# Second attention per pair of heads, routing per batch, last Fourier slots beside the attention's steps

## The chip, the cores and the metric

The kernel runs on one core of one Trainium2 chip. The time is the device time of one execution in microseconds (us). The engines work beside one another, each through its own list in order, and meet at semaphores: TensorE (PE; its weight loads are PEld), VectorE (DVE), ScalarE (ACT), GpSimd (POOL) and SyncE (SP), which issues nearly all DMAs. PE writes to PSUM, which has 8 banks of 128 partitions x 512 float32; DVE and ACT read PSUM, POOL reads and writes SBUF alone.

## The reference

Eight batches (B) of 64 channels x 256 positions (L) go through two layers. All sums are float32.

```python
h = conv1d(x)                                  # 64 -> 128 channels, 9 taps, to (8, 256, 128)
h = h + fourier_attention(layernorm(h))        # 8 heads of 16; score = prod_d sin(q-k)/(q-k), to the 4th power
h = h + expert(layernorm(h))                   # one of 16 experts per batch, chosen by the batch's mean
n = layernorm(h)
q, k, v = n @ Wq.T, n @ Wk.T, n @ Wv.T         # 8 heads of 64
h = h + (softmax(q @ k.T / 8) @ v) @ Wo.T + n  # the second attention; its residual is n
m = layernorm(h)
w = top-2 softmax of (m @ gate_w + gate_b)     # per position, 8 experts
h = h + sum_e w[e] * (relu(m @ w1[e] + b1[e]) @ w2[e] + b2[e])
```

## The kernel before, in words

**Fourier slots.** The 64 heads of the Fourier attention (8 per batch) are worked off in 128 half-head slots `u` (`NUNIT`); the loops at L669 (ACT), L939 (DVE) and L1292 (PE) run from -4 to 147 (`NSLOT`). In a slot PE fills four pairs of PSUM banks (`fill`, L1275), ACT and DVE multiply sines and differences together (L642, L923, L930). POOL ends a head in `quotient` (L454 to L479), some 17 us long. `side(u, place)` puts the small steps of the next batch (convolution, layernorm, projections) and of the batch before (division, projection, routing and expert of layer 0) between them. Slots 128 to 147 hold only what the last heads and the last batch still need: `attend` (L1287), `divide_o`, `project_o`, `gate`, `load_expert` on SP, `expert`, `add_expert`, and `last_stats` (L868), the moments for the next layernorm.

**Second attention.** When all batches are through, `ln_math` (L201) makes mean and 1/std for all 16 tiles, ACT helping with a square root. PE then runs `pe_batch` (L1393) for each batch: 16 steps m, each one head and one half of the queries:

- `logits` (L1351): q (64 rows x 128 columns, the weights) against k (256 columns), one matmul; the heads lie at rows 0 to 63 or 64 to 127 in turn;
- `maxima` (L988, DVE), exponentials with their sum (L720, ACT), `turn_prob` (L1358): two transposes, `copy_pt` (L994, DVE);
- `values` (L1369): the transposed probabilities are the weights (128 x 128), v with 64 columns streams, two matmuls.

Between the steps of a batch stand its other works and those of the next batch: `turn_norm1` (L1250), six `project_in` (L1336, L1340: 2 x 256 or 1 x 512 columns), `norm_o` (division by the sum, DVE), `turn_o1` (L1380, four transposes) with a copy on ACT, and `project_out` (L1390, four matmuls), each of the last three twice per batch.

**Routing and experts.** After the last batch come `add_wo`, `ln_math` again, `normalise`, transposes and router logits for all batches (L1432 to L1445), 18 steps of top-2 (L1079 to L1099) and the first `pad_weights`. Then 4 groups of two batches go through 8 experts each (`experts`, L1484): `hidden` (L1470, two matmuls of 512 columns), a ReLU on ACT (L755), `second` (L1479, eight matmuls), four multiply-adds on DVE (L1124). One DMA (L369) writes all of h at the end.

An f32 matmul stands as two records on PE and two on PEld (L1351: 128 matmuls, 256 records); a transpose as one.

Of the kernel before, what the change touches and what calls it, by code (L numbers as in the profile page):

```python
# [15 lines left out]
P = 128  # L16
# [33 lines left out]
NG = 4  # L50

# [9 lines left out]
def build(nc, x, conv_w, conv_b, w_qk, w_v, w_proj, b_proj, param_r, gate0_w, gate0_b, exp0_w, exp0_b,  # L61
          wq1, wk1, wv1, wo1, gate1_w, gate1_b, w1, b1, w2, b2, q_rows, ident_in, out):
    with ExitStack() as ctx:
# [39 lines left out]
        stats = sb("stats", [P, NT, 6])  # L103
        ln = sb("ln", [P, 10, NT])
        mean, rstd = ln[:, 0, :], ln[:, 1, :]
        norm = [sb(f"norm{i}", [P, C]) for i in range(4)]
        norm_t = [sb(f"norm_t{i}", [P, L]) for i in range(2)]
# [8 lines left out]
        agg = {k: sb("agg_" + k, [P, 2, 2]) for k in ("in", "ffn")}  # L116
        bst = {k: sb("bst_" + k, [P, 2, 6]) for k in ("in", "ffn")}
        lnw = {k: sb("lnw_" + k, [P, 8, 2]) for k in ("in", "ffn")}
        nrm = {k: sb("nrm_" + k, [P, 2, C]) for k in ("in", "o", "ffn")}
        nrm_t = {k: sb("nrm_t_" + k, [P, L]) for k in ("in", "o", "ffn")}  # L120


        magic_col = sb("magic_col", [P, 2])
        arg = [sb(f"arg{s}", [P, 2, L]) for s in range(2)]
        turns = sb("turns", [P, 2, L])
        left = [sb(f"left{s}", [P, 2, L]) for s in range(2)]
# [12 lines left out]
        num_f = sb("num_f", [P, 2, L])  # L139
        den_f = sb("den_f", [P, 2, L])  # L140
        num_x = sb("num_x", [P, 2, L])
        den_pair = sb("den_pair", [P, L])
        rec_pair = sb("rec_pair", [P, L])
        ratio = sb("ratio", [P, 2, L])
# [16 lines left out]
        q1, k1 = ([t[:, z, :].rearrange("p (a t) -> p a t", a=4) for z in range(2)] for t in num)  # L161
        v1 = [den[0][:, z, :].rearrange("p (a t) -> p a t", a=2) for z in range(2)]
        all_t = den[1][:, :, :].rearrange("p a n -> p (a n)")
        o1 = eight[:, 0, 0, :]
        o1_t = eight[:, 0, 1, :].rearrange("p (a t) -> p a t", a=4)
        route = eight[:, 1].rearrange("p a n -> p (a n)").rearrange("p (i t e) -> p i t e", i=8, t=NT)
        neg_max = sb("neg_max", [P, 16])
        row_sum = sb("row_sum", [P, 16])
        row_rec = sb("row_rec", [P, 16])
        prob = [sb(f"prob{i}", [P, L]) for i in range(2)]  # L170
        prob_t = [sb(f"prob_t{i}", [P, 2, P]) for i in range(2)]
# [12 lines left out]
        stats_done = sem("stats_done"); ln_chain = sem("ln_chain"); ln_var = sem("ln_var"); ln_std = sem("ln_std")  # L184
        v_set = sem("v_set")
        bst_made = {k: sem("bst_made_" + k) for k in ("in", "ffn")}
        agg_made = {k: sem("agg_made_" + k) for k in ("in", "ffn")}
        ln_step = {k: sem("ln_step_" + k) for k in ("in", "ffn")}
        ln_ready = {k: sem("ln_ready_" + k) for k in ("in", "ffn")}
        nrm_made = {k: sem("nrm_made_" + k) for k in ("in", "o", "ffn")}  # L190
        nrm_turned = {k: sem("nrm_turned_" + k) for k in ("in", "o", "ffn")}
        nrm_t_made = {k: sem("nrm_t_made_" + k) for k in ("in", "o", "ffn")}
# [6 lines left out]
        LNC = [0]  # L199

        def ln_math(dve, nth):  # L201

            def step(ins):
                LNC[0] += 1
                ins.then_inc(ln_chain, 1)
                dve.wait_ge(ln_chain, LNC[0])
            dve.wait_ge(stats_done, NT * (nth + 1))
            me, m2e, mo, m2o = stats[:, :, 1], stats[:, :, 2], stats[:, :, 4], stats[:, :, 5]
            s, d, d2, v, v2, var, sd, y, t = (ln[:, i, :] for i in (2, 3, 4, 5, 6, 7, 8, 9, 2))
            nc.vector.tensor_tensor(s, me, mo, ALU.add)  # L210
            nc.vector.tensor_tensor(d, me, mo, ALU.subtract)
            step(nc.vector.tensor_tensor(v, m2e, m2o, ALU.add))
            nc.vector.tensor_scalar(mean, s, 0.5, None, ALU.mult)
            nc.vector.tensor_tensor(d2, d, d, ALU.mult)
            step(nc.vector.tensor_scalar(v2, v, 1.0 / C, LN_EPS, ALU.mult, ALU.add))
            nc.vector.scalar_tensor_tensor(var, d2, 0.25, v2, ALU.mult, ALU.add).then_inc(ln_var, 1)
            dve.wait_ge(ln_std, nth + 1)
            step(nc.vector.reciprocal(y, sd))

            step(nc.vector.tensor_tensor(t, y, y, ALU.mult))  # L220
            step(nc.vector.tensor_tensor(t, t, var, ALU.mult))
            step(nc.vector.tensor_scalar(t, t, -0.5, 1.5, ALU.mult, ALU.add))
            step(nc.vector.tensor_tensor(rstd, y, t, ALU.mult))

        def ln_sqrt(act, nth):
            act.wait_ge(ln_var, nth + 1)
            nc.scalar.activation(ln[:, 8, :], ln[:, 7, :], ACT.Sqrt).then_inc(ln_std, 1)


        class Turn:  # L230
            def __init__(self, name):
                self.norm_ready = sem(name + "_norm_ready")
                self.norm_used = sem(name + "_norm_used")
                self.turned = sem(name + "_turned")
                self.copied = sem(name + "_copied")
                self.t_used = sem(name + "_t_used")

        t7, t8 = (Turn(f"t{n}") for n in (7, 8))

# [16 lines left out]
        y_taken = sem("y_taken")  # L256
        p_done = sem("p_done"); p_act = sem("p_act"); p_dve = sem("p_dve")
        s_done = sem("s_done"); s_max = sem("s_max"); s_exp = sem("s_exp")
        pt_done = sem("pt_done"); pt_copied = sem("pt_copied"); pv_done = sem("pv_done"); o_norm = sem("o_norm")
        rr = sem("rr"); ot_done = sem("ot_done"); ot_copied = sem("ot_copied"); wo_done = sem("wo_done"); wo_sum = sem("wo_sum")  # L260
        h_add = sem("h_add")
        l_done = sem("l_done"); l_taken = sem("l_taken"); r_iota = sem("r_iota"); r_chain = sem("r_chain"); r_exp = sem("r_exp")
        wp_ready = sem("wp_ready"); wp_turned = sem("wp_turned"); wp_copied = sem("wp_copied")
        b2_done = sem("b2_done"); h_done = sem("h_done"); hid_ready = sem("hid_ready")
        e_done = sem("e_done"); e_sum = sem("e_sum"); out_done = sem("out_done"); wp_zero = sem("wp_zero")

        def wait(eng, s, value):

            if not isinstance(value, int) or value > 0:
                eng.wait_ge(s, value)  # L270

# [4 lines left out]
        def _(sp):  # L276
# [91 lines left out]
            sp.wait_ge(e_sum, 1)  # L368
            sp.dma_start(out.rearrange("b (u p) c -> p (b u) c", p=P), h[:, :, :]).then_inc(out_done, 16)  # L369
            sp.wait_ge(out_done, 16)  # L370

        @block.gpsimd
        def _(pool):
# [44 lines left out]
            def third_piece(b, s):  # L418
# [3 lines left out]
                nc.gpsimd.tensor_tensor(piece[s][2][:, :, :], left[s][:, :, :], piece[s][1][:, :, :],  # L422
                                        ALU.subtract).then_inc(piece_made[s][2], 1)

            def side(u):
                ahead, step = (u + 4) // UB + 1, (u + 4) % UB
                if 0 < ahead < B:
                    if step == 4:
# [9 lines left out]
                if 0 <= behind < B:  # L438
                    if step == 10:
                        layer_scale("ffn", behind)  # L440
# [1102 lines left out]
```

## Time and profile before

| | us |
|---|---|
| median of 3 runs (lowest to highest) | 1631.89 (1629.59 to 1631.97) |
| the profiled execution's own time | 1632.1 |
| its span, first to last instruction | 1630.3 |
| busy PE / DVE / ACT / POOL | 1173.8 / 1255.2 / 1007.7 / 1042.7 |
| last product of the Fourier slots (L923) ends | 1162.3 |
| second attention's first projection (L1336) starts | 1207.45 |
| last `project_out` (L1390) starts | 1471.4 |
| first `hidden` (L1470) / last multiply-add (L1124) starts | 1494.3 / 1624.4 |

The page cuts the span into 40 slices of 40.8 us: Fourier slots up to slice 28, their tail in slice 29, the second attention in 30 to 35, routing in 36, experts in 37 to 39. The windows of one view cut at the stages' ends are read for what each stage has to do; the timeline of a stage shows the order of its steps.

### The profile page before, as it was taken

The page shows a single profiled execution, that of the slowest core. Times are in us where ns is not written, and L with a number is a line of the kernel's source. Part 1 is how long each engine was busy: PE and PEld are TensorE (multiplying, and loading weights), DVE is VectorE, ACT ScalarE, POOL GpSimd, SP SyncE. Part 2 cuts the span into 40 slices and gives each one's busy share as a digit, 9 for nine tenths or more (in the row PEclk, how much of TensorE's full clock was granted, in tenths as well). Part 3 has the DMA queues.
Part 4 walks back from the last instruction along what each step waited for, and adds up shares of the span by engine and source line. Part 5 has one row for each costly group of instructions (what it writes and reads, how often), then busy time and mean ns, then how long its engine had stood idle before and what let it go on. Part 6 is the DMA issues. An engine that isn't in the chain of part 4 may idle for free.

```text
span 1630.3 us, 18750 instructions
## 1 busy us (share of the span) xinstructions
PE 1173.8 (72%) x5140; PEld 589.5 (36%) x5140; DVE 1255.2 (77%) x1690; ACT 1007.7 (62%) x1462; POOL 1042.7 (64%) x757
## 2 busy tenths in 40 slices
PE   4557666766766676676667666666459999996998
PEld 3113222322322232232223222222236666764776
DVE  0898999889889988988998899999524556554332
ACT  2777777677777777777776777777423333332332
POOL 3599999989989998998999899899900000000000
PEclk9999999999999999999999999999997999995999
DMA  2300000000000000000000000000000000000000
GB/s 65 92 18 15 8 6 22 15 6 18 16 8 5 22 15 6 15 17 8 6 19 15 6 15 18 7 8 0 2 2 1 1 0 0 0 1 1 1 0 26
DMA packets 29019, 20.66 MB, mean 13 GB/s; under 512 B 6524, under 2 KB 25574, under 8 KB 28934
## 3 DMA queue, kind: packets, MB, share of 16 engines
q1 hardware_dynamic: 28358, 19.43, 4.5%
q8 instruction: 33, 0.54, 0.1%
q14 instruction: 52, 0.43, 0.1%
q10 hardware_dynamic: 576, 0.26, 0.1%
HBM read 12.33 MB, written 7.34 MB: 12 GB/s over the span
## 4 chain that ended last, share of the span: by engine, by line
PE 43%; DVE 26%; issue 19%; ACT 6%; POOL 5%; SPq 1%; DMA 0%; DVEq 0%; ACTq 0%; POOLq 0%
DVE num L923 15%; PE pair L1275 10%; DVE rec_pair L937 5%; PE pair L1351 5%; PE pair L1479 4%; PE pair L1287 4%; PE pair L1470 3%; PE pair L1369 3%; PE pair L1358 3%; ACT den L629 2%; PE pair L1156 2%; PE pair L1336 2%; DVE den L930 2%; ACT pair L642 2%; PE pair L1390 1%
## 5 line engine op out<-in xcount | busy, mean ns | idle before, releaser
L1275 PE MATMUL pair<-q_op,k_op 10*128 10x512 bf16 x2048 | 534.4, 603 | 387.2 <-DVE num L923 312.7
L930 DVE SCALAR_TENSOR_TENSOR den<-pair,den 128x1024 f32<-128x1024 f32 x384 | 462.0, 1218 | 59.3 <-PE pair L1275 56.3
L642 ACT ACTIVATE pair<-pair 128x1024 f32<-128x1024 f32 x384 | 381.3, 1006 | 139.1 <-PE pair L1275 138.1
L923 DVE SCALAR_TENSOR_TENSOR num<-pair,num 128x1024 f32<-128x1024 f32 x384 | 443.2, 1200 | 25.5 <-ACT pair L642 25.5
L1275 PEld LDWEIGHTS pair<-q_op,k_op 10*128 10x128 bf16 x2048 | 97.3, 100 | 745.7 <-DVE num L923 429.0
L629 ACT ACTIVATE den<-pair 128x1024 f32<-128x1024 f32 x128 | 131.1, 1024 | 129.7 <-PE pair L1275 129.7
L466 POOL TENSOR_TENSOR eight<-eight 128x1024 f32<-128x1024 f32 x64 | 150.3, 2348 | 69.2 <-ACT eight L648 69.2
L444 POOL TENSOR_TENSOR eight<-den 128x1024 f32<-128x1024 f32 x64 | 150.8, 2357 | 9.4 <-DVE den L930 9.4
L444 POOL TENSOR_TENSOR eight<-num 128x1024 f32<-128x1024 f32 x64 | 154.4, 2413 | 2.0 <-DVE num L923 2.0
L475 POOL TENSOR_TENSOR eight<-eight 128x1024 f32<-128x1024 f32 x64 | 150.7, 2355 | 0.0
L1287 PEld LDWEIGHTS pair<-v_ext,weight 128*128 128x128 f32 x512 | 118.6, 322 | 73.4 <-issue 60.7
L636 ACT ACTIVATE num<-pair 128x1024 f32<-128x1024 f32 x128 | 131.1, 1024 | 18.7 <-PE pair L1275 10.7
L1287 PE MATMUL pair<-v_ext,weight 128*128 128x17 f32 x512 | 132.2, 380 | 12.0 <-ACT weight L661 12.0
L720 ACT ACTIVATE prob<-pair,neg_max 128x256 f32<-128x256 f32 x128 | 60.7, 474 | 129.0 <-DVE neg_max L988 128.5
L937 DVE RECIPROCAL rec_pair<-den_pair 128x128 f32<-128x128 f32 x128 | 120.7, 943 | 5.2 <-POOL den_pair L473 5.1
L988 DVE TENSOR_REDUCE neg_max<-pair 128x1 f32<-128x256 f32 x128 | 54.1, 423 | 89.5 <-PE pair L1351 88.8
L1124 DVE SCALAR_TENSOR_TENSOR h<-pair,eight,h 128x128 f32 (+1 forms) x128 | 36.3, 345 | 82.1 <-PE pair L1479 81.8
L755 ACT ACTIVATE hid<-pair,b_sb 128x512 f32<-128x512 f32 x64 | 44.0, 687 | 79.7 <-PE pair L1470 76.9
L1351 PE MATMUL pair<-num 64*128 64x256 f32 x256 | 92.1, 443 | 0.9 <-DVE den L984 0.9
L444 POOL TENSOR_TENSOR den_f<-eight 128x512 f32<-128x512 f32 x64 | 81.7, 1277 | 5.0
L451 POOL TENSOR_TENSOR ratio<-num_x,rec_pair 128x512 f32<-128x512 f32 x64 | 81.3, 1270 | 5.0
L479 POOL TENSOR_TENSOR num_x<-num_f,den_f 128x512 f32<-128x512 f32 x64 | 81.3, 1270 | 5.0
(190 smaller groups left out, 1667.3 us busy)
## 6 DMA issues: line engine op xcount, KB each, us to landing
k_op<-k_pieces SPq DMA_DIRECT2D x256, 12.0 KB
q_op<-q_pieces SPq DMA_DIRECT2D x256, 12.0 KB
q_pieces<-piece SPq DMA_DIRECT2D x48, 64.0 KB, 1.5
k_pieces<-piece SPq DMA_DIRECT2D x48, 64.0 KB, 1.6
xs<-in_x SPq DMA_DIRECT2D x16, 64.0 KB, 2.9
w_sb<-in_w SPq DMA_DIRECT2D x1, 1024.0 KB
out<-h SPq DMA_DIRECT2D x1, 1024.0 KB, 5.1
q_op<-in_q_rows SPq DMA_DIRECT2D x16, 40.0 KB
```

The lines of the kernel that those rows point to most:

```text
L444: return nc.gpsimd.tensor_tensor(dst, src[:, :, 0:n], src[:, :, n:2 * n], ALU.mult)
L466: nc.gpsimd.tensor_tensor(den8, den8, scale_f, ALU.mult).then_inc(den_scaled, 1)
L475: nc.gpsimd.tensor_tensor(num8, num8, scale_f, ALU.mult).then_inc(num_scaled, 1)
L629: nc.scalar.activation(den[u // 2 % 2][:, u % 2, :], pair[PAIR["d0"]][:, :], ACT.Copy, scale=LANE_SCALE).then_inc(act_done["d0"], 1)
L636: nc.scalar.activation(num[u // 2 % 2][:, u % 2, :], pair[PAIR["n0"]][:, :], ACT.Sin).then_inc(act_done["n0"], 1)
L642: nc.scalar.activation(a[:, :], a[:, :], ACT.Sin).then_inc(act_done[c], 1)
L923: nc.vector.scalar_tensor_tensor(n, pair[PAIR[c]][:, :], scale, n, ALU.mult, ALU.mult).then_inc(taken[c], 1)
L930: nc.vector.scalar_tensor_tensor(d, pair[PAIR[c]][:, :], 1.0, d, ALU.mult, ALU.mult).then_inc(taken[c], 1)
L937: nc.vector.reciprocal(rec_pair[:, cols], den_pair[:, cols]).then_inc(rec_done, 1)
L1275: mm = nc.tensor.matmul(a[:, t * 512:(t + 1) * 512], k_op[j][r:r + ROWS, lane, par * P:(par + 1) * P], q_op[j][r:r + ROWS, :, lane, :], st ...
L1287: mm = nc.tensor.matmul(bank[ATTEND][:, t * (DH + 1):(t + 1) * (DH + 1)], weight4[i % 2][:, kt, t * P:(t + 1) * P], v_ext[:, i, kt, :], st ...
L1351: nc.tensor.matmul(bank[4 + m % 2][:, 0:L], q1[z][r:r + D1, g // 2, u * P:(u + 1) * P], k1[z][r:r + D1, g // 2, :], start=True, stop=True) ...
```

## The change

**Second attention.** The unit is a pair of heads `p` (32 of them, `NPAIR`). `logits(p)` makes four matmuls, the two heads in turn, each head into its own PSUM bank (three banks in rotation). Maxima are taken for two query halves at once (2 x 512 elements), the four exponentials stay, POOL divides the probabilities by their sums (`share_out`) before they are transposed (8 transposes into two banks, copied by ACT and DVE). In `values` v is now the weights (64 columns) and the transposed probabilities stream (256 columns); head 0 writes partitions 0 to 63, head 1 partitions 64 to 127 of one bank, so that the output comes out already transposed: `norm_o`, `turn_o1` and `copy_o1` are gone, and `keep_o1` copies 256 columns per pair.

**Ticks.** Loops with a step of a batch become 64 unrolled ticks: tick t < 32 does `logits(t)`, `turn_prob(t-2)`, `values(t-3)`; ticks 32 to 63 do an expert each (32 of them). Layernorm "at" and "mo", their turns, `project_in`, `project_out`, router logits and top-2 (`choose`, per two batches) stand at fixed ticks of each batch's four. `values`, the turns, `project_out` and the router logits share one bank (SIDE). The layernorms use DVE's `bn_aggr` and POOL's `layer_scale` (8 small instructions), as the first layer does; `ln_math` and ACT's square root are gone.

**Fourier slots.** Each engine runs slots -4 to 127 as before; slots 128 to 147 run one after each of the ticks 0 to 19. The first batch's layernorm, turn, and projections, and the second's layernorm, move into the side places of slots 111 to 126. Batch 7 uses another bank (ATTEND) for its late steps. `last_stats` is gone. POOL goes through all 64 `quotient`s before its first tick.

**Output.** Four DMAs of a quarter each, as groups finish.

```diff
-            def logits(b, z, m):
-                wait(pe, s_exp, b * 16 + (m - 1))
-                nc.tensor.matmul(bank[4 + m % 2][:, 0:L], q1[z][r:r + D1, g // 2, u * P:(u + 1) * P],
-                                 k1[z][r:r + D1, g // 2, :], start=True, stop=True).then_inc(s_done, 1)
+            def logits(p):
...
+                wait(pe, s_exp, 2 * p - 1)
+                for u in range(2):
+                    for e in range(2):
+                        r = slice(D1 * e, D1 * e + D1)
+                        mm = nc.tensor.matmul(bank[(2 * p + e) % 3][:, u * L:(u + 1) * L], q1[z][r, a, u * P:(u + 1) * P],
+                                              k1[z][r, a, :], start=True, stop=True)
...
-                    mm = nc.tensor.matmul(o_ps[:, g * D1:(g + 1) * D1], prob_t[m % 2][:, a, :],
-                                          v1[z][:, a, g * D1:(g + 1) * D1], start=(a == 0), stop=(a == 1))
+                for kt in range(2):
+                    for e in range(2):
+                        g = 2 * a + e
+                        mm = nc.tensor.matmul(bank[SIDE][D1 * e:D1 * e + D1, 0:L], v1[b % 2][:, kt, g * D1:(g + 1) * D1],
+                                              prob_t[p % 2][:, e, kt * L:(kt + 1) * L], start=(kt == 0), stop=(kt == 1))
...
+            def share_out(p):
+                pool.wait_ge(rec1_made, p + 1)
+                a = prob[p % 3].rearrange("p e u k -> p (e u) k")
+                nc.gpsimd.tensor_tensor(a, a, row_rec[:, p % 4, :].unsqueeze(2).to_broadcast([P, 4, L]),
+                                        ALU.mult).then_inc(p_norm, 1)
...
+            def tick(t):                                  # PE
+                a, k = t % 4, t - NPAIR
+                if t < NPAIR:
+                    logits(t)
+                if k == 0:
+                    for n in range(2):
+                        hidden(n)
+                if 0 <= k < NG * E1 - 1:
+                    hidden(2 * k + 2)
...
+                if 0 <= t - 2 < NPAIR:
+                    turn_prob(t - 2)
+                if 0 <= t - 3 < NPAIR:
+                    values(t - 3)
...
+                if 0 <= k < NG * E1 - 1:
+                    hidden(2 * k + 3)
...
+                if k >= 0:
+                    second(k)
...
+            for u in range(-4, NUNIT):                    # PE, DVE and ACT alike
+                slot(u)
+            for t in range(NTICK):
+                tick(t)
+                if NUNIT + t < NSLOT:
+                    slot(NUNIT + t)
...
-            sp.wait_ge(e_sum, 1)
-            sp.dma_start(out.rearrange("b (u p) c -> p (b u) c", p=P), h[:, :, :]).then_inc(out_done, 16)
+            for g in range(NG):
+                sp.wait_ge(y_added, 4 * E1 * (g + 1))
+                sp.dma_start(rows[:, 4 * g:4 * g + 4, :], h[:, 4 * g:4 * g + 4, :]).then_inc(out_done, 16)
```

## Rows read from the trace of the kernel before

**Rows 1.** The page's slices: TensorE's granted clock in tenths.

```profile
PEclk9999999999999999999999999999997999995999
```

**Rows 2.** Windows by stage: busy us (records) of PE, PEld, DVE, ACT, POOL; granted clock.

```profile
400.00:1160.00 760.00, 503.49 (x1988) 196.44 (x1988) 707.80 (x735) 568.03 (x709) 694.15 (x490) 1.00 0.04 11
1162.00:1206.00 44.00, 16.26 (x56) 12.29 (x56) 9.95 (x41) 9.60 (x20) 20.07 (x20) 1.00 0.01 3
1206.00:1241.00 35.00, 32.25 (x97) 21.45 (x98) 11.47 (x29) 9.37 (x25) 0.00 (x0) 0.67 0.00 1
1241.00:1474.00 233.00, 228.51 (x1296) 158.51 (x1294) 134.88 (x355) 91.54 (x282) 0.00 (x0) 0.99 0.00 0
1474.00:1509.00 35.00, 25.07 (x82) 17.31 (x83) 14.58 (x58) 9.05 (x22) 0.00 (x0) 0.57 0.00 1
1509.00:1625.00 116.00, 114.53 (x644) 82.27 (x642) 38.97 (x137) 41.24 (x60) 0.00 (x0) 1.00 0.00 0
```

**Rows 3.** Timeline of POOL, last head: start us, us, what; from L466 it never stops.

```profile
1168.45 2.33 POOL L466 TENSOR_TENSOR eight<-eight 128x1024 f32<-128x1024 f32 x1
...
1177.87 1.26 POOL L479 TENSOR_TENSOR num_x<-num_f,den_f 128x512 f32<-128x512 f32 x1
```

**Rows 4.** Timeline of PE, one step m of the second attention and the next's start.

```profile
1256.87 0.70 PE L1351 MATMUL pair<-num 64*128 64x256 f32 x2
1257.50 0.44 PE L1358 MATMUL pair<-ident,prob 128*128 128x128 f32 x2
1257.77 0.56 PE L1369 MATMUL pair<-den,prob_t 128*128 128x64 f32 x4
1258.26 0.70 PE L1351 MATMUL pair<-num 64*128 64x256 f32 x2
```

**Rows 5.** Timeline of both, steps with added work: the logits that open them.

```profile
1264.72 0.70 PE L1351 MATMUL pair<-num 64*128 64x256 f32 x2
...
1267.92 0.70 PE L1351 MATMUL pair<-num 64*128 64x256 f32 x2
...
1270.23 0.70 PE L1351 MATMUL pair<-num 64*128 64x256 f32 x2
...
1272.54 0.70 PE L1351 MATMUL pair<-num 64*128 64x256 f32 x2
```

**Rows 6.** Timeline of PE in a Fourier slot: four fills in four row groups.

```profile
1142.01 0.61 PE L1275 MATMUL pair<-q_op,k_op 10*128 10x512 bf16 x4 [0.44 <-ACT num L636]
```

**Rows 7.** Groups of instructions from 1206 on: DVE and ACT; busy us, mean ns.

```profile
L720 ACT ACTIVATE prob<-pair,neg_max 128x256 f32<-128x256 f32 x128 | 60.7, 474 | 129.0 <-DVE neg_max L988 128.5 <-PE pair L1358 0.5
L988 DVE TENSOR_REDUCE neg_max<-pair 128x1 f32<-128x256 f32 x128 | 54.1, 423 | 89.5 <-PE pair L1351 88.8 <-issue 0.2
L984 DVE COPY den<-pair 128x512 f32<-128x512 f32 x8 | 5.5, 682 | 1.2 <-PE pair L1340 1.2
```

**Rows 8.** The page's groups: POOL's product of 128 x 1024.

```profile
L466 POOL TENSOR_TENSOR eight<-eight 128x1024 f32<-128x1024 f32 x64 | 150.3, 2348 | 69.2 <-ACT eight L648 69.2
```

**Rows 9.** Timeline of POOL, one `layer_scale`: first and last of its 8 instructions.

```profile
1190.53 0.20 POOL L397 TENSOR_TENSOR lnw_ffn<-agg_ffn,eps_col 128x2 f32<-128x2 f32 x1 [10.06 <-DVE agg_ffn L794]
...
1192.86 0.22 POOL L410 TENSOR_SCALAR lnw_ffn<-lnw_ffn 128x2 f32<-128x2 f32 x1
```

**Rows 10.** Two lines' weight loads, 128 x 128 f32: ns min/median/max, first and last.

```profile
L1287 PEld LDWEIGHTS pair<-v_ext,weight x512: 286/333/338, 95.1 to 1183.4; 128*128 128x128 f32 x171
L1369 PEld LDWEIGHTS pair<-den,prob_t x512: 186/192/337, 1219.6 to 1467.6; 128*128 128x128 f32 x171
```

**Rows 11.** Chain of waits, experts: the same `hidden` in two groups in succession.

```profile
1527.05 1.91 PE pair L1470 x4
...
1557.62 1.91 PE pair L1470 x4
```

**Rows 12.** DMA issues: KB each, us from issue to landing.

```profile
xs<-in_x SPq DMA_DIRECT2D x16, 64.0 KB, 2.9
out<-h SPq DMA_DIRECT2D x1, 1024.0 KB, 5.1
```

More of the change, by code:

```diff
@@ L50 @@
 NG = 4
+NPAIR = B * H1 // 2
+NTICK = NPAIR + NG * E1
 CHUNKS = ["d0", "n0", "dA", "nA", "dB", "nB", "dC", "nC"]
@@ new lines, in add_expert1 @@
+            def add_expert1(k):
+                g, e = k // E1, k % E1
+                dve.wait_ge(e_done, k + 1)
+                if e == 0:
+                    dve.wait_ge(b2_added, g + 1)
+                else:
+                    dve.wait_ge(y_added, 4 * k)
+                for t in range(4):
+                    n = 4 * g + t
+                    nc.vector.scalar_tensor_tensor(h[:, n, :], bank[(3, 6)[k % 2]][:, t * C:(t + 1) * C], WT[:, n, e:e + 1],
+                                                   h[:, n, :], ALU.mult, ALU.add).then_inc(y_added, 1)
@@ L1145, in _ @@
+            for u in range(-4, NUNIT):
+                slot(u)
+            for t in range(NTICK):
+                tick(t)
+                if NUNIT + t < NSLOT:
+                    slot(NUNIT + t)
         @block.tensor
@@ L1417, in _ @@
-            turn_norm1(0)
-            for n in range(6):
-                project_in(0, 0, n)
-            logits(0, 0, 0)
-            pe_batch(0, 0, True, False)
-            with pe.Fori(0, B // 2 - 1) as it:
-                for z in range(2):
-                    pe_batch(it * 2 + (z + 1), 1 - z, False, False)
-            pe_batch(B - 1, 1, False, True)
-            values(B - 1, 1, 15)
-            turn_o1(2 * B - 1, B, False)
-            project_out(2 * B - 1, B, False)
-            pe.sem_inc(t8.norm_used, 4)
@@ new lines, in project_out @@
+            def project_out(b):
+                pe.wait_ge(o1_kept, 4 * b + 4)
+                pe.wait_ge(o1_kept, min(4 * b + 6, NPAIR))
+                if b == B - 1:
+                    pe.wait_ge(nrm_t_made["mo"], B - 2)
+                for u in range(2):
+                    for a in range(4):
+                        mm = nc.tensor.matmul(bank[SIDE][:, u * C:(u + 1) * C], o1[b % 2][:, a, u * P:(u + 1) * P],
+                                              wo1_sb[:, a, :], start=(a == 0), stop=(a == 3))
+                mm.then_inc(wo_done, 1)
@@ L1482, in second @@
                 mm.then_inc(e_done, 1)
-            def experts(g, last):
-                for e in range(E1):
-                    if e + 1 < E1:
-                        hidden(g, e + 1)
-                    elif not last:
-                        hidden(g + 1, 0)
-                    if e == 6 and not last:
-                        biases(g + 1, 1)
-                    second(g, e)
-                    if not last:
-                        if e == 3:
-                            turn_weights(g + 1)
-                        if e >= 5:
-                            biases(g + 1, (0, 2, 3)[e - 5])
```

885 lines of the change are left out of this document (449 added, 436 removed).

## The prediction

> **What bounds the kernel now.** I read the windows by stage first [rows 2]: the span falls into stages with different limits. In the Fourier slots DVE is busy 707.80 of 760 us, POOL 694.15, PE 503.49: DVE sets the pace and the change leaves its products alone. In the tail, 1162 to 1206, nobody is: 44 us with PE busy 16, POOL 20, one chain of small steps. In the second attention, 1241 to 1474, PE is busy 228.51 of 233 us, DVE 134.88, ACT 91.54, POOL nothing: PE's order of instructions is the bound. Routing, 1474 to 1509, is a chain again, at a granted clock of 0.57. The experts, 1509 to 1625, are PE's (114.53 of 116). So the change touches 468 of the 1630 us, and what it can win lies in three places: the tail, the routing, and PE's time per step of the second attention. Then I read PE's timeline of single steps, since a busy PE says nothing of what its time goes to [rows 4 and 5].
>
> **What a step costs PE now.** One step m takes 1258.26 - 1256.87 = 1.39 us: logits 0.63, two transposes 0.27, values 0.49 [rows 4]. Steps with project_in take 1270.23 - 1267.92 and 1272.54 - 1270.23 = 2.31, so one project_in costs 0.92. It has 512 columns in four records, so a record of 256 columns costs 0.23 [rows 5]. The step with project_out and project_in takes 3.20, so four matmuls of project_out cost 3.20 - 1.39 - 0.92 = 0.89. Logits are two records of 256, 0.46; their 0.63 holds 0.17 more, which I put down to going from the full array to 64 rows and back.
>
> **The change, part by part.**
>
> *Logits.* Four matmuls, 8 records of 0.23. Beside one another or not? In the Fourier slots four fills, each in its own 32 rows, all start within a time of 0.61 for the four, which is one record's length [rows 6]: matmuls in different rows run side by side. The two heads lie in different rows and write different banks. But PE starts in order and each head has two records: the second head's first goes beside the first head's second, and so on. 8 records then fill 5 places: 5 x 0.23 = 1.15 us, against 8 x 0.23 = 1.84 with none side by side. No row shows it for f32; I take 1.15, the nearest row, and keep 1.84.
>
> *Transposes.* Eight at 0.27 / 2: 1.08 us.
>
> *Values.* Four matmuls, again 8 records of 256 columns, in two halves of the columns: 1.15 or 1.84. No row shows matmuls in different columns; by rows 6, which are nearest, 1.15. The Trainium skill (TensorEngine Tiling (Array Packing), Key Properties) says that tiles in rows as in columns work independently, and, against this change, that going from one division of the array to another drains it. The trace agrees as to rows, with the 0.61 for four fills and the 0.17 in the logits; of columns it shows nothing. By the first half alone the tick below is 3.38, by the second with its drains 3.89.
>
> *Changes of the array.* Per tick three (rows, full, columns) at 0.17: 0.51.
>
> *Sum per tick:* 1.15 + 1.08 + 1.15 + 0.51 = 3.89 us for what now takes four steps, 5.56; with nothing side by side 5.27. For 32 ticks 124.5 us.
>
> *Per batch:* six project_in 5.52, project_out 8 matmuls 1.78, two turns of two transposes 0.54, router logits two small matmuls 0.4 (estimate: four records like those of values, 0.49 less the change). 8.2, for eight batches 65.9. `turn_o1` is gone.
>
> *Already done when the steady run begins:* project_in of batch 0 (5.5, in Fourier slots), first of batch 1 (0.9), logits 0 to 2 and two turns (4): 10.4 less. So 124.5 + 65.9 - 10.4 = 180 us of PE for the second attention and the routing.
>
> *The other engines per tick.* DVE: two maxima and one copy of 512 (0.68 each, by L984), reciprocals 0.2, a copy of 256 (0.42): 2.7, and per batch some 6 for copies, moments and top-2: 4.2 per tick. ACT: four exponentials of 0.47, a copy of about 0.6 and per batch 4.5: 3.6. POOL: one product of 128 x 1024, 2.35, and per batch two scalings of 1192.86 + 0.22 - 1190.53 = 2.6 and an add of 0.7: 3.8 [rows 7 to 9]. PE: 3.89 + 8.2 / 4 = 5.9. So PE stays the bound with a third of room, and division on POOL is hidden: the probabilities of pair t-1 are shared out in tick t and turned in t+1. If POOL's product took twice its row (a broadcast along the inner axis has no row), POOL would be at 6.2 per tick, level with PE.
>
> *Waits added.* `values`, turns, project_out and router logits hand one bank round: each tick has one hand-over in which PE waits for ACT's or DVE's copy while project_in, turn_prob and `second` stand queued behind. DVE does two maxima (1.4) ahead of `add_wo` and `keep_logits`; PE has 2 to 3 us of transposes and projections ahead of `values`. And DVE's `keep_second` waits for the end of PE's tick, with `keep_o1` behind it, which the next turn and project_out wait for, after logits of 1.3. I take 0.3 us per tick, 9 us; from 0 to 1.3, which is the sum of two copies (0.68 + 0.42) and a little.
>
> *The start.* POOL must finish `quotient(63)` before its first share_out. It works without a stop from 1168.45 to 1177.87 + 1.26 = 1179.1 [rows 3], since ACT's near-reciprocal comes behind the exponentials of tick 0 but POOL has its two folds to do meanwhile. Plus 2.35: turn_prob(0) can start at 1181.5. Ticks 0 to 2 lie before it. To that come the "at" steps in slots 111 to 126: six project_in at the lower clock (about 1.8 each) and a few DVE copies, in slots that have no next batch to prepare: 4 us (from 0, as many side steps as other batches have, to 11, all of it on the path). Steady run from 1186.
>
> *The clock.* The page's slices show 9 up to slice 29 [rows 1], but a weight load of L1287 takes 333 ns in all Fourier slots, and L1369's, of the same shape, 192 at a granted 0.99 and up to 337 in the stretch at half [rows 10]: TensorE is at its lower level (1.2 GHz) through the Fourier slots. It came to the upper level (2.4 GHz) for good only at 1241, after 35 us at 0.67 in which PE was busy 32 [rows 2]. Now the dense run begins at 1186. I take 10 us at the lower level, worth 5 (0 to 18: the 35 us at 0.67 again, half of it lost, 17.5). Routing's 35 us at 0.57 are gone, since there is no gap before the experts.
>
> *The tail's steps* cost PE 6 us (16.26 busy at the lower level, less what falls before 1186) and have a tick each, 5.9 us, which is more than any link of their chain needs; SP's two expert loads have two ticks.
>
> *The end of attention:* 1186 + 180 + 6 + 9 + 5 = 1386.
>
> *Experts.* Same matmuls: a group takes 1557.62 - 1527.05 = 30.57 us [rows 11], four 122.3; PE-bound, POOL not needed. 1508.3. Loop branches go, unrolled code comes; I cost both at nothing, since PE is busy 114.53 of 116.
>
> *Output.* Last multiply-adds 1.2. Then a quarter of h: between 2.9 (64 KB) and 5.1 (1024 KB) [rows 12]; I take 3.5, and 0.4 to issue it. 1513.4.
>
> The profiled execution took 1632.1 for a span of 1630.3, so 1.8 comes on top: 1515. It lies 0.2 from the median, 1631.89, which needs no correction. Told by stage: tail 44 to 24, attention 268 to 200 (with the routing's 35 inside), experts 116 to 122, end 5.5 to 4.
>
> **Rivals.**
>
> *Only rows run side by side.* Values in columns go one by one: 0.69 x 32 = 22 more, of which a few us of waits are covered: 1533. For it: no row shows columns.
>
> *Neither.* 44 more, waits covered (9): 1550. For it: all rows with two at once are bf16, one record each. Against: the fills differ in nothing else.
>
> *Hand-overs bind.* Each tick waits 1.3 us instead of 0.3: 32 more, 1547. For it: four users of one bank and DVE's order. Against: PE has 2 to 3 us of other work between.
>
> *Fewer stalls.* No waits, no time lost at the lower clock, records packed closer: 1495.
>
> *TensorE stays at its lower level (slower than before).* PE's 180 + 6 us take double: 1186 + 372 + 9 + 122.3 + 4.9 + 1.8 = 1696. It decides from the point where 117 of those 186 us are lost, that is, when two thirds of the attention run at 1.2 GHz. For it: from 1217 to 1241 PE was nearly always busy and still granted half. Against: once up, the same steps kept 0.99 for 233 us, and the new tick streams 256 columns per record in values, where it now streams 64.
>
> *It doesn't overlap as it says.* Were the tail waited for link by link before the first ticks, 20 us would come back: 1535, inside the range.
>
> **How the numbers follow.** Forecast 0.48; only rows 0.20; neither 0.11; hand-overs (and the tail's) 0.13; fewer stalls 0.05; lower clock 0.03. The cases up to hand-overs and neither give 1495 to 1550; the unknown terms (clock 0 to 18, start 0 to 11, waits) add some 10: 1485 to 1562 holds 8 in 10. A time within 0.2%, 3 us, is no change that can be told; only the last rival, or a part of it, ends there or beyond: faster 0.96, same 0.01, slower 0.03.
>
> **What would show it.** Logits: the two heads' records starting 0 apart and 0.23 apart in turn; 1.15 from first to last. Values likewise, in columns; if their records start 0.21 or more apart throughout, the first rival holds. Ticks: 5.9 to 6.2 us between logits of successive pairs, PE busy over 90% from 1190 on. POOL: first share_out at about 1179 to 1183, then idle a third. The granted clock up before 1200 and not down again until the end. DVE's idle time ended by PE, not PE's by DVE. The prediction is wrong if PE waits for POOL or for `keep_o1` in most ticks, or if the windows of the attention show a clock under 0.9.

## The result, and the profile after

The changed kernel takes 1492.69 us (median of 4 runs, 1491.89 to 1493.81) against 1631.93 (1629.59 to 1633.79): a ratio of 0.9161, 95% interval 0.9136 to 0.9185. The forecast was 1515, the range 1485 to 1562. So the sign and the range held, and the kernel is 22 us faster than forecast. Its profiled execution took 1492.08, for a span of 1490.3.

The page's slices of the changed kernel, PE's busy tenths and the granted clock, to set beside [rows 1]:

```profile
PE   4565766667676767676766676666677699999998
...
PEclk9999999999999999999999999999999999999999
```

Nine in every slice: the two dips of before (slices 29 to 30 and 35 to 36) are gone. The row also reads nine in the Fourier slots, where TensorE is at its lower level [rows 10]; the last section comes back to that. Next the windows by stage, for [rows 2]: end of the Fourier slots, start of the ticks, ticks 3 to 31, the mixed end of the attention, the experts.

```profile
1165.00:1184.00 19.00, 13.42 (x48) 9.42 (x48) 9.08 (x23) 11.42 (x35) 18.41 (x12) 1.00 0.01 4
1184.00:1196.00 12.00, 9.42 (x37) 7.82 (x38) 4.01 (x7) 2.79 (x8) 7.14 (x12) 1.00 0.00 0
1196.00:1349.00 153.00, 148.46 (x985) 100.30 (x984) 96.36 (x253) 92.45 (x318) 80.57 (x124) 1.00 0.01 2
1349.00:1390.00 41.00, 38.77 (x236) 27.84 (x237) 17.09 (x66) 12.80 (x25) 9.02 (x26) 1.00 0.00 1
1390.00:1485.00 95.00, 92.71 (x520) 65.93 (x521) 35.55 (x142) 35.21 (x56) 0.00 (x0) 1.00 0.03 9
```

From 1196 to 1349 PE is busy 148.46 of 153 us, so it stands still for 4.5, while POOL (80.57), DVE (96.36) and ACT (92.45) have a third or more to spare. PE bounds the attention, as before and as predicted. Where the 140 us of span went, by marks of both traces:

| stretch | before, us | after, us | difference |
|---|---|---|---|
| to the end of the last Fourier product | 1162.3 | 1167.7 | +5.3 |
| from there to the steady run (first projection; first `turn_prob`) | 45.1 | 18.9 | -26.2 |
| attention, routing and experts, to the last multiply-adds' start | 417.0 | 299.8 | -117.2 |
| from there to the end of the span | 5.9 | 3.9 | -2.0 |

The third row holds most of it. PE's timeline of one tick, for [rows 4] (start us, us, line, shape, records):

```profile
1262.11 1.13 PE L1388 MATMUL pair<-prep 64*128 64x256 f32 x8
1263.38 0.41 PE L1198 MATMUL pair<-ident,nrm_at 128*128 128x128 f32 x2
1263.63 1.02 PE L1308 MATMUL pair<-wv_sb,at_t 128*128 128x512 f32 x2
1264.49 1.04 PE L1402 MATMUL pair<-ident,num 128*128 128x128 f32 x8
1265.46 1.08 PE L1429 MATMUL pair<-den 128*64 128x256 f32 x8
1266.47 1.13 PE L1308 MATMUL pair<-wv_sb,at_t 128*128 128x512 f32 x2
1267.53 1.13 PE L1388 MATMUL pair<-prep 64*128 64x256 f32 x8
```

From start to next start: logits 1.27 us (to L1198), transposes 0.97 (L1402 to L1429), values 1.01 (L1429 to L1308). That is 3.25 us for what took four steps of 1.39, 5.56, before. With the projections and turns between them this tick is 5.42 (1267.53 - 1262.11); from the logits of pair 3 (1191.70) to those of pair 31 (1345.52) 28 ticks average 5.49. Over the ticks 4 to 31 transposes and values keep to their 0.97 and 1.01 but for a few, while the logits take 1.06 in 14 of 28 ticks and 1.16 to 1.83 in the others, all of them with a turn (L1198) or a `project_out` (L1442) behind. In all 14 that operation starts 0.10 to 0.15 us behind the end of DVE's `keep_o1` (L1015), which it waits for; in the tick above, L1198 at 1263.38 behind this:

```profile
1262.83 0.41 DVE L1015 COPY eight<-pair 128x256 f32<-128x256 f32 x1
```

The mean of the logits over the 28 ticks is 1.24. The starts of single records, read from the same trace, explain the three numbers:

```
logits     1262.109 1262.115 | 1262.429 1262.435 | 1262.645 1262.651 | 1262.860 1262.867   next operation 1263.385
transposes 1264.490 1264.600 1264.709 1264.818 1264.927 1265.036 1265.145 1265.255         next operation 1265.457
values     1265.457 1265.464 | 1265.724 1265.730 | 1265.940 1265.946 | 1266.155 1266.162   next operation 1266.471
```

The records of the two heads start 6 to 7 ns apart, in pairs, in the logits (64 rows each) and in the values (64 columns each): 8 records in 4 places. A place is 0.216 us; behind the first one the next follows at 0.32 (logits) and 0.267 (values).

### The profile page after: what moved, and what is told of

It reads as the page before. It is cut to its first block, busy times and chain, and to the rows that moved or that the text cites. A ratio compares the mean times of both kernels' runs of the same rounds, so it can differ in the third digit from the quotient of the medians.

```text
span 1490.3 us, 17307 instructions
## 1 busy us (share of the span) xinstructions
PE 1070.7 (72%) x4820; PEld 514.7 (35%) x4820; DVE 1209.7 (81%) x1560; ACT 1004.6 (67%) x1499; POOL 1140.7 (77%) x925
## 4 chain that ended last, share of the span: by engine, by line
PE 38%; DVE 27%; issue 20%; ACT 7%; POOL 6%; SPq 1%; DVEq 0%; DMA 0%; POOLq 0%; ACTq 0%
DVE num L949 17%; PE pair L1332 11%; DVE rec_pair L963 6%; PE pair L1494 4%; PE pair L1482 4%; PE pair L1344 4%; PE pair L1174 3%; ACT den L647 2%; DVE den L956 2%; PE pair L1304 2%; PE pair L1429 2%; PE pair L1402 2%; ACT pair L660 2%; PE pair L1388 1%; POOL eight L441 1%
## 5 line engine op out<-in xcount | busy, mean ns | idle before, releaser
L647 ACT ACTIVATE den<-pair 128x1024 f32<-128x1024 f32 x128 | 131.1, 1024 | 124.9 <-PE pair L1332 124.9
L441 POOL TENSOR_TENSOR eight<-eight 128x1024 f32<-128x1024 f32 x64 | 150.4, 2349 | 68.8 <-ACT eight L666 68.6
L419 POOL TENSOR_TENSOR head<-eight 128x512 f32<-128x512 f32 x128 | 162.8, 1272 | 10.0
L1107 DVE SCALAR_TENSOR_TENSOR h<-pair,eight,h 128x128 f32<-128x128 f32 x128 | 36.0, 344 | 74.9 <-PE pair L1494 74.9
L454 POOL TENSOR_TENSOR head<-head 128x512 f32<-128x512 f32 x64 | 81.3, 1270 | 5.0
L426 POOL TENSOR_TENSOR head<-head,rec_pair 128x512 f32<-128x512 f32 x64 | 81.3, 1271 | 4.9
L469 POOL TENSOR_TENSOR num<-num,row_rec 128x1024 f32<-128x1024 f32 x21 | 39.8, 1895 | 48.3 <-DVE row_rec L996 48.3
L666 ACT ACTIVATE eight<-eight,recip_col 128x1024 uint32<-128x1024 int32 x64 | 72.9, 1139 | 0.0
L1482 PE MATMUL pair<-head,w_sb 128*128 128x512 f32 x128 | 63.2, 604 | 4.1 <-ACT hid L737 4.1
```

The lines of the kernel that those rows point to most:

```text
L419: return nc.gpsimd.tensor_tensor(dst, src[:, :, 0:n], src[:, :, n:2 * n], ALU.mult)
L441: nc.gpsimd.tensor_tensor(den8, den8, scale_f, ALU.mult).then_inc(den_scaled, 1)
L647: nc.scalar.activation(den[u // 2 % 2][:, u % 2, :], pair[PAIR["d0"]][:, :], ACT.Copy, scale=LANE_SCALE).then_inc(act_done["d0"], 1)
L1482: nc.tensor.matmul(bank[n % 3][:, :], w1_sb[:, m // 2, m % 2 * P:(m % 2 + 1) * P], all_t[:, g * 512:(g + 1) * 512], start=True, stop=True) ...
```

## The experiments

Within one group of runs the changed kernel was run again and gave 1489.57 (1489.05 to 1491.8; e0_after), under what I expected. Its profile beside the first one shows where the 3 us lie: the steady run begins at 1186.6 in both, but the lower level of the clock ends sooner.

> The changed kernel itself, as the base for the small differences of this call: 1492.7 +- 1.5.

PE's timeline of the changed kernel, first profile:

```profile
1177.19 2.08 PE L1388 MATMUL pair<-prep 64*128 64x256 f32 x8
1179.20 2.08 PE L1304 MATMUL pair<-at_t,wq_sb 128*128 128x256 f32 x4
1186.58 1.97 PE L1402 MATMUL pair<-ident,den 128*128 128x128 f32 x8 [5.30 <-POOL den L469]
1188.34 1.91 PE L1304 MATMUL pair<-at_t,wk_sb 128*128 128x256 f32 x4
...
1193.71 1.94 PE L1304 MATMUL pair<-at_t,wq_sb 128*128 128x256 f32 x4
1195.49 1.04 PE L1402 MATMUL pair<-ident,num 128*128 128x128 f32 x8
```

and of its second run, e0_after:

```profile
1188.32 1.91 PE L1304 MATMUL pair<-at_t,wk_sb 128*128 128x256 f32 x4
1190.02 1.05 PE L1344 MATMUL pair<-v_ext,weight 128*128 128x17 f32 x8
1191.00 1.13 PE L1388 MATMUL pair<-prep 64*128 64x256 f32 x8
1192.07 1.13 PE L1304 MATMUL pair<-at_t,wq_sb 128*128 128x256 f32 x4
```

The eight transposes take 1.97 us at the lower level and 1.04 at the upper; the upper one begins at 1195.4 in the first, at 1190.2 in the second. The 5 us more at half speed are worth 2.6, and the spans differ by 2.7 (1490.3 and 1487.6). So two runs of the same program differ by nearly 3 us through this alone, and smaller differences are not read below.

**Does the order of the two heads matter?** The prediction let PE start in order, which gave 5 places for 8 records. e1_rows writes the logits head by head, e2_cols the values, e3_both both.

```diff
-                for u in range(2):
-                    for e in range(2):
+                for e in range(2):
+                    for u in range(2):
```

(for e2_cols the same with `kt` in place of `u`)

> The changed kernel, with the four logits matmuls of a pair in the order head 0, head 0, head 1, head 1 instead of head by head in turn. Theory (heads in different rows run side by side, and only neighbours in the order do): the 8 records need 6 places of 0.21 us instead of 4, 0.43 us per tick; 32 ticks, of which PE idles 0.16 each in the changed kernel, so 9 to 14 us slower: 1502 to 1507. Rival 1 (PE pulls the other head's matmul forward, order does not matter): 1492.7 +- 2. Rival 2 (with a head on its own nothing runs side by side): 0.85 x 32 = 27 us, 1515 to 1520.

> The changed kernel, with the four values matmuls of a pair in the order head 0, head 0, head 1, head 1. Theory (heads in different columns of the array run side by side as those in rows do): 6 places of 0.21 us instead of 4, 0.43 us per tick, 9 to 14 us slower: 1502 to 1507. Rival (the trace's equal starts in values are not real concurrency, or order does not matter): 1492.7 +- 2.

> Both orders of the two experiments before, in one kernel. If PE is the bound in each tick, the two costs add: 2 x 14 less little, 1515 to 1521; if either is covered by waits for other engines, less than the sum. Rival (one of the two is all there is): as that one alone.

1489.81, 1490.79 and 1489.97 us; ratios 0.9136 (0.9116 to 0.9156), 0.914 (0.9119 to 0.916) and 0.9137 (0.9117 to 0.9158): no difference from the changed kernel (1489.57 in e0_after, of another group). My theory fell. In e1_rows' trace the records start in pairs as before, 13 ns apart instead of 7: the second head's first record starts beside the first head's first, ahead of the first head's second matmul, which comes earlier in the program. That the pairs are of different heads shows in the semaphore that the last record of each head raises: in program order these would be the 4th and the 8th record, in the trace they are the 7th and the 8th, the last pair. The Trainium skill (TensorE: Matmul & The Clock Gate, Part 3, The mechanism) says that matmuls start and end in program order ("strict FIFO, no reordering"). For two heads in different rows, and in e2_cols in different columns, these rows disagree with it as to the start, and the measurement decides.

But these runs can't show what running side by side is worth, since they don't undo it; equal starts might even be only how the trace writes the records.

**What is side by side worth?** e9_rows_apart makes the second head's logits wait until the first's have ended; e10_cols_apart does that with the values. e11_rows_wait and e12_cols_wait have the wait alone, behind all four matmuls.

```diff
 e9_rows_apart (logits)
-                for u in range(2):
-                    for e in range(2):
+                for e in range(2):
+                    if e == 1:
+                        pe.wait_ge(s_done, 2 * p + 1)
+                    for u in range(2):
 e10_cols_apart (values)
-                for kt in range(2):
-                    for e in range(2):
+                for e in range(2):
+                    if e == 1:
+                        pe.wait_ge(pv_done, 2 * p + 1)
+                    for kt in range(2):
 e11_rows_wait (behind logits)
+                pe.wait_ge(s_done, 2 * p + 2)
 e12_cols_wait (behind values)
+                pe.wait_ge(pv_done, 2 * p + 2)
```

> The second head's two logits matmuls wait until the first head's have ended. Theory (tiles in different rows have their own queues and run side by side, in whatever order the program gives them): 8 records then fill 8 places of 0.21 us instead of 4, 0.84 us more per tick and 0.1 to 0.2 for the wait itself; over 32 ticks 27 + 3 to 6, less at most 4 us of PE's idle time that is covered: 1517 to 1524 against 1490 to 1493 of the changed kernel. Rival (the equal starts in the trace are only how the records are written, and the two heads go one after the other anyway): only the wait costs, 1493 to 1499, the same as the run that has the wait alone.

> The same for values, in columns: the second head's matmuls wait until the first head's have ended. Theory: 8 places of 0.21 us instead of 4, 27 + 3 to 6 us, less what the wait for the copies hides: 1514 to 1524. Rival (columns go one by one, only rows run side by side): 1493 to 1499, the same as the run that has the wait alone.

> The logits as in the changed kernel, in the order row, row, row, row, and only behind all four a wait until they have ended: the price of the wait alone. Both theories: 0.1 to 0.2 us per tick, 1493 to 1499.

> The values as in the changed kernel, and only behind all four a wait until they have ended. Both theories: 0.1 to 0.2 us per tick, 1493 to 1499.

| run | median (lowest to highest) | ratio to before (95%) |
|---|---|---|
| e9_rows_apart | 1523.92 (1523.74 to 1527.73) | 0.9345 (0.9313 to 0.9376) |
| e11_rows_wait | 1492.99 (1492.52 to 1496.41) | 0.9154 (0.9123 to 0.9185) |
| e10_cols_apart | 1525.6 (1524.5 to 1526.74) | 0.9353 (0.9321 to 0.9385) |
| e12_cols_wait | 1494.36 (1493.81 to 1495.41) | 0.9165 (0.9134 to 0.9197) |

Rows are worth 1523.92 - 1492.99 = 30.9 us, columns 1525.6 - 1494.36 = 31.2. The theory held (e10_cols_apart lies 1.6 over its upper end), and the rival that nothing runs side by side is out. PE's timelines show the same per tick. Logits of e9_rows_apart, then of e11_rows_wait, each with the operation that follows:

```profile
1273.49 2.31 PE L1390 MATMUL pair<-num 64*128 64x256 f32 x8
1275.73 0.44 PE L1198 MATMUL pair<-ident,nrm_mo 128*128 128x128 f32 x2
```

```profile
1270.58 1.13 PE L1388 MATMUL pair<-prep 64*128 64x256 f32 x8
1271.86 2.02 PE L1443 MATMUL pair<-wo_sb,eight 128*128 128x128 f32 x16
```

Values of e10_cols_apart, then of e12_cols_wait:

```profile
1273.55 2.21 PE L1431 MATMUL pair<-den 128*64 128x256 f32 x8
1275.69 1.13 PE L1304 MATMUL pair<-at_t,wk_sb 128*128 128x256 f32 x4
```

```profile
1271.38 1.08 PE L1429 MATMUL pair<-den 128*64 128x256 f32 x8
1272.56 0.49 PE L1248 MATMUL pair<-w_sel,nrm_t_ffn 128*128 128x128 f32 x2
```

Logits 2.24 us instead of 1.28, values 2.14 instead of 1.18: 0.96 more each in the ticks shown. The values keep to this difference in nearly every tick, and 32 times 0.96 is 30.7, against 31.2 by the medians. The logits of e11_rows_wait take 1.23 in most ticks and up to 1.98 where the next operation waits for `keep_o1`; those of e9_rows_apart take 2.24 in 27 of 28 ticks, so the hand-overs now lie inside them. Over 28 ticks the means are 2.25 and 1.34, and 0.90 times 32 is 29 of the 30.9. Four places of 0.216 are 0.86. What is over is not the wait as such, which both runs of a pair have (1.23 in e11_rows_wait where the changed kernel has 1.06), but in good part the second head's own start: its second record follows at 0.32 (values: 0.267), like the first head's, instead of 0.216.

**What is the overlap of the tail worth?** e4_tail lets all engines run slots 128 to 147 before the first tick.

```diff
-            for u in range(-4, NUNIT):
+            for u in range(-4, NSLOT):
                 slot(u)
             for t in range(NTICK):
                 tick(t)
-                if NUNIT + t < NSLOT:
-                    slot(NUNIT + t)
```

(on PE, DVE and ACT; POOL's `ratios(63)` and side steps likewise, and two of PE's waits with them)

> The changed kernel with slots 128 to 147 all before the first tick on every engine, as before the change (expert of batch 6 no longer waits for the second turn of the attention, which waits for that batch's sum instead). Theory (the tail's chain is what the overlap hides): its last sum comes 40.6 us after the last Fourier product, as in the kernel before, that is at 1208; then logits, maxima, exponentials, division, so that the first turn_prob starts at about 1215 instead of 1186.6; the tail's 6 us of PE are no longer in the ticks: 20 to 27 us slower, 1513 to 1520. Rival (the start is bound by POOL's last head anyway and PE catches up): under 8 us slower, 1493 to 1500.

1515.97 us (1515.4 to 1516.54), 0.9312 (0.9271 to 0.9352): 26.4 slower than e0_after. PE's timeline of e4_tail:

```profile
1199.17 0.69 PE L1193 MATMUL pair<-ident,nrm_ffn 128*128 128x128 f32 x2 [4.78 <-ACT nrm_ffn L514]
...
1204.09 0.77 PE L1241 MATMUL pair<-w_sel,nrm_t_ffn 128*128 128x128 f32 x2 [3.46 <-DMA b_sel<-in_exp_b]
...
1207.18 2.08 PE L1381 MATMUL pair<-prep 64*128 64x256 f32 x8
...
1219.19 1.43 PE L1395 MATMUL pair<-ident,den 128*128 128x128 f32 x8
```

PE again waits link by link (4.78 for ACT, 3.46 for the load of an expert's bias), and the first `turn_prob` starts at 1219.2 instead of 1186.6, 32.6 later. Of these 26.4 stay. The other 6.2 hold the tail's work that the ticks no longer carry, and a clock that is up sooner (the first transposes take 1.43 instead of 1.97); no run takes the two apart.

**Is the division on POOL hidden?** e5_nodiv leaves the division out but for one column of each row (so its output is not the attention's); e8_div2 does it twice, the first time into a tile that nothing reads.

```diff
 e5_nodiv
-                a = prob[p % 3].rearrange("p e u k -> p (e u) k")
-                nc.gpsimd.tensor_tensor(a, a, row_rec[:, p % 4, :].unsqueeze(2).to_broadcast([P, 4, L]),
+                a = prob[p % 3].rearrange("p e u k -> p (e u) k")[:, :, 0:1]
+                nc.gpsimd.tensor_tensor(a, a, row_rec[:, p % 4, :].unsqueeze(2),
 e8_div2
...
+                nc.gpsimd.tensor_tensor(scratch[:, :, :], a, rr, ALU.mult).then_inc(scr_done, 1)
                 nc.gpsimd.tensor_tensor(a, a, rr, ALU.mult).then_inc(p_norm, 1)
```

> The changed kernel with the division left out but for one column per row (POOL's product of 128 x 1024 becomes one of 128 x 4; the probabilities are not divided, so the output is not the reference's). Theory (division is hidden behind PE, and only the first one lies on the path, at the start): 1.9 us less at the start and nothing per tick, 1489 to 1492. Rival (turn_prob waits for POOL in many ticks): 32 times a few tenths of a us, 1480 or less.

> The changed kernel with POOL's division done twice per tick, the first time into a tile that nobody reads. Theory (POOL has a third of room per tick): POOL 3.4 to 5.3 us per tick against PE's 5.5; only the first, 1.9 us, lies on the path, and up to 4 more in ticks that also hold a layer_scale: 1494 to 1499. Rival (PE's turn_prob runs close behind POOL): 1.9 us in most ticks, 1520 to 1550.

Without it 1488.29 us (1487.59 to 1491.58), 0.9123 (0.9106 to 0.914); twice, 1501.19 (1500.51 to 1502.65), 0.9223 (0.9193 to 0.9253). So the division costs some 1.3 us against e0_after, which ran in another group, and that is inside what the clock alone can make; a second one costs 11.6 (same group), over what I had expected and far under the rival. In the changed kernel's waits from 1196 to 1349 (who waited for whom: us, times, longest) POOL waits for DVE, not PE for POOL:

```profile
POOL num L469 <- DVE row_rec L996: 48.3, 15, 5.2
ACT num L720 <- DVE neg_max L990: 25.5, 13, 3.3
POOL den L469 <- DVE row_rec L996: 21.3, 8, 4.3
...
DVE den L1004 <- PE pair L1402: 14.3, 22, 1.4
```

With two (e8_div2, the window to its first `hidden`, then a group of weight loads with the idle time ahead of them):

```profile
1196.00:1358.90 162.90, 151.00 (x983) 99.69 (x983) 100.38 (x255) 93.39 (x320) 133.10 (x152) 1.00 0.01 2
```

```profile
L1406 PEld LDWEIGHTS pair<-ident,num 128*128 128x128 f32 x152 | 17.0, 141 | 9.3 <-POOL num L474 7.1 <-issue 1.8
```

POOL is busy 133.10 of 162.90, PE stands still for 11.9 us instead of 4.6 (e0_after, to its first `hidden`), and the weight loads of the transposes now wait for POOL. POOL's mean room was 47%, but it waits for each pair's sums first and PE wants the result one tick on. In 12 of the 29 ticks from 1194 to 1356 the transposes wait and start 0.05 us behind POOL's second product, and in 6 of the 12 the eight small instructions of a layernorm stand just ahead of the products in POOL's list: in such ticks a second 1.9 us doesn't fit. The rest of the 11.6 is a first `turn_prob` 2.1 us later and some 2 that I can't place.

**A better version.** PE's longest wait is the 5.30 us ahead of the first `turn_prob`, for POOL, which is still at the last head's quotient. e6_dve2 makes the first two divisions on DVE.

```diff
                 nc.vector.reciprocal(row_rec[:, p % 4, :], row_sum[:, p % 4, :]).then_inc(rec1_made, 1)
+                if p < 2:
+                    dve.wait_ge(rec1_made, p + 1)
+                    a = prob[p % 3].rearrange("p e u k -> p (e u) k")
+                    nc.vector.tensor_tensor(a, a, row_rec[:, p % 4, :].unsqueeze(2).to_broadcast([P, 4, L]),
+                                            ALU.mult).then_inc(p_norm, 1)
...
-                if 0 <= t - 1 < NPAIR:
+                if 2 <= t - 1 < NPAIR:
                     share_out(t - 1)
```

> The changed kernel with the first two divisions on DVE instead of POOL, which is still busy with the last Fourier head. Theory (PE waits 5.3 us for POOL before the first turn_prob, and nothing else is late there): turn_prob(0) starts at about 1181.3 instead of 1186.6, all else 5 us earlier, 1487 to 1489. Rival (something else is late next: ACT's and DVE's place in the tail slots, the last head's ratios): 1491 to 1494.

1486.6 us (1485.43 to 1487.32), 0.9129 (0.9099 to 0.9159): 3.0 faster than the changed kernel beside it, with no run of the one inside the runs of the other. It is the fastest kernel here. Its timelines, PE, then DVE, then POOL:

```profile
1181.59 1.41 PE L1407 MATMUL pair<-ident,den 128*128 128x128 f32 x8
...
1191.18 1.10 PE L1309 MATMUL pair<-at_t,wk_sb 128*128 128x256 f32 x4 [1.76 <-ACT num L623]
1192.21 1.75 PE L1393 MATMUL pair<-num 64*128 64x256 f32 x8
```

```profile
1175.26 1.82 DVE L1000 TENSOR_TENSOR den<-den,row_rec 128x1024 f32<-128x1024 f32 x1
...
1182.53 1.22 DVE L1000 TENSOR_TENSOR num<-num,row_rec 128x1024 f32<-128x1024 f32 x1
```

```profile
1173.66 2.34 POOL L441 TENSOR_TENSOR eight<-eight 128x1024 f32<-128x1024 f32 x1
1176.07 2.12 POOL L419 TENSOR_TENSOR head<-eight 128x512 f32<-128x512 f32 x1
1178.28 1.26 POOL L426 TENSOR_TENSOR head<-head,rec_pair 128x512 f32<-128x512 f32 x1
...
1182.61 2.27 POOL L419 TENSOR_TENSOR head<-eight 128x512 f32<-128x512 f32 x1
```

The first `turn_prob` comes 5.0 us sooner, as expected, but only 3 arrive at the end (the time is below the expected 1487 to 1489 because its base was 3 lower): PE then stands still for 1.76 us behind ACT's copy, and the logits at 1192.21 are spread over 1.75 instead of 1.13, at the clock's lower level (granted 0.86 from 1184 to 1196), which comes back for 3.4 us.

## Why the prediction was right, and where it was 22 us off

**The mechanism held.** Both heads run side by side in rows and in columns, PE stays the bound, POOL's division and the tail hide behind it, and the clock stays up. Inside the changed kernel the runs price rows at 31, columns at 31 and the tail at 26: 88 of the 140 us. The other 52 were not taken apart by runs. By the windows, what has no counterpart after 1195.5 is the routing's 35 us and the stretch of 35 us at 0.67 [rows 2], where a third lost to the clock would be 12 (an estimate). That these make up the rest is argued, not shown.

One figure beside the sum is wrong: told by stage, the attention before was put at 268 us with the routing's 35 inside; from 1206 to 1509 it is 303 [rows 2]. The 1515 doesn't rest on it.

**The start: right, by two errors.** I said 1186, the trace has 1186.58. The Fourier slots grew by 5.3 us where I said 4. POOL's product takes 1.90 us where I took 2.35: the row of a product of two full tiles [rows 8] was no price for one with a broadcast operand. POOL's timeline:

```profile
1183.41 1.26 POOL L454 TENSOR_TENSOR head<-head 128x512 f32<-128x512 f32 x1
1184.63 1.90 POOL L469 TENSOR_TENSOR den<-den,row_rec 128x1024 f32<-128x1024 f32 x1
```

**PE per tick: the term that was mis-sized.** From 1186 on I had 327.4 us to the end of the span; 303.7 were measured, 23.7 less. The sum per tick was 3.89 us; where nothing is waited for, the trace has 3.23.

| part, with one change of the array each | forecast, us | measured, us |
|---|---|---|
| logits | 1.15 + 0.17 = 1.32 | 1.06 + 0.09 = 1.15 |
| transposes | 1.08 + 0.17 = 1.25 | 0.97 |
| values | 1.15 + 0.17 = 1.32 | 1.01 + 0.10 = 1.11 |

The 0.09 and the 0.10 lie on a `project_in` between values and logits, which takes 1.06 there and 0.87 between a turn and transposes: its first record behind the values is followed at 0.32 instead of 0.216 (the change out of the 64 columns), the logits follow its last at 0.309 (the change into the 64 rows). 0.66 us times 32 is 21.1 of the 23.7, and the ticks, named at 5.9 to 6.2, average 5.49. Two steps failed. "But PE starts in order" gave five places of 0.23; there are four of 0.216, 0.29 less in logits and in values, and e1_rows to e3_both show that the program's order has no part in it. And the transposes' 0.27 for two [rows 4] held part of a change of the array: in the trace of before the first transpose behind the 64 rows is followed at 0.166, the second at 0.109. I multiplied that by four, where transposes follow one another at 0.109 and all eight are done in 0.97. In return the changes cost more than the 0.17 that I read from the logits of before: 0.29 in the logits (1.15 less four places) and 0.25 in the values.

**The waits: nearly right.** I took 0.3 us per tick. The logits' mean of 1.24 instead of 1.06 holds 0.18, and little stands elsewhere: by the profile PE is idle for 4.5 us in the 153 (of the 1.27 above, 1.13 count as busy). The prediction's own sign of being wrong, a wait for `keep_o1` in most ticks, came about in half of them, 14 of 28; but such a wait costs 0.10 to 0.77 us, not the 1.3 of the rival.

**The clock, the tail, the output: right.** 10 us at the lower level were forecast, worth 5; the trace has 8.8 (1186.6 to 1195.4), but e0_after has 3.6; that the forecast met the first of the two is luck. The tail's work in the ticks was put at 6 us; e4_tail leaves 6.2 for it and the clock together. The last store takes 2.3 us for 256 KB, 1.2 less than the 3.5 I took between the two rows of [rows 12]:

```profile
out<-h SPq DMA_DIRECT2D x4, 256.0 KB, 2.3
```

With 21.1 for the ticks, some 3 for the waits (0.1 times 32), 2.6 for 48 `project_in` of 0.865 instead of 0.92 and 1.2 for the store, 28 us are accounted for, so some 4 went the other way; no run looked for them.

**The rivals.** "Only rows" (1533) and "neither" (1550) were the right questions. They did not come about, but their prices were too low, 22 us each where the runs show 31: they rested on the same five places (eight less four places of 0.216 would be 28). Without either the sum of the runs gives 1490 + 62 = 1552, a figure that no run tested with both at once. "Fewer stalls" (1495, chance 0.05) names the time that came about, and in part its reason, records packed closer. "Lower clock", "hand-overs" and "doesn't overlap" are refuted by the windows, by the waits' 0.18 us per tick and by e4_tail.

## What to carry to other kernels

Two matmuls that use half of the array's rows or half of its columns each are worth pairing: here each pairing halved the streaming time of f32 matmuls, in both program orders that were tried, and a single wait between the two took it back. When a busy engine is repriced, take the spacing from start to start of single records rather than durations of groups, and look whether such a spacing already holds a change from one kind of work to another before adding that. And an engine with half of its time free is not free in every step: the second division did not fit although POOL's mean share had room for it.

## What the runs showed of the hardware

- f32 matmuls in different 64 rows, and in different 64 columns, start 6 to 7 ns apart in alternating order and 13 ns apart when written one head after the other; kept apart by a wait they cost 0.90 us (rows, mean) and 0.96 us (columns) more per pair of heads than with the wait behind both.
- A 128 x 1024 f32 product on POOL takes 1.895 us with an operand that is broadcast along the inner axis, 2.35 with two full ones.
- DVE's product of two SBUF operands and POOL's products slow each other, and in e6_dve2 it is the later one that loses: DVE's 128 x 1024 took 1.82 when it started 0.74 before the end of POOL's L441, which kept its 2.34, and 1.22 when it started first. POOL's 128 x 512 behind it took 2.12 and 2.27, against 1.27 on average in the changed kernel. The Trainium skill (GPSIMD Engine Reference, 8. Key points) says that POOL shares its SBUF interfaces with VectorE and that they contend when a DVE instruction has two SBUF inputs; these rows agree.
- In e0_after the granted clock of the window from 1184 to 1196 reads 1.00, though four records of `project_in`, of the same shape, take 1.91 us at 1188.32 and 1.13 at 1192.07. In these traces the column reads full up to the first change; there the engine's own durations tell the level (1.2 or 2.4 GHz).
